# Lists over 128 partitions, ranks in two parts, unrolled scatters and attention loops, and a four-head mask carried as bits

**Trace summary.** How to read it: one execution, slowest core, us unless ns; L and a number is a source line. 1 busy time by engine, 2 the same in 40 slices (tenths; PEclk the granted TensorE clock), 3 DMA queues, 4 the chain that set the end, 5 groups by cost and what they waited for, 6 DMA issues and landing times. The chain is left out here.

```text
span 10055.8 us, 144831 instructions
## 1 busy us (share of the span) xinstructions
PE 6109.4 (61%) x35637; PEld 3938.2 (39%) x35637; DVE 5459.0 (54%) x17908; ACT 2977.3 (30%) x7270; POOL 6420.8 (64%) x6186
## 2 busy tenths in 40 slices
PE   0000000943389920577777477777369999989798
PEld 0000000941145510355555355555235555544566
DVE  8884001942222200577777577777458787777222
ACT  0000000421122200233333133333146666666111
POOL 0688887887767776677777577777556666555000
PEclk9999999976689965798888688888655555555899
DMA  3111221210010000344445344444131111277000
GB/s 107 24 19 19 23 23 22 47 23 3 3 25 2 2 2 4 70 102 102 102 102 95 54 103 102 102 102 98 15 17 11 11 11 11 10 10 9 19 0 26
DMA packets 630176, 410.37 MB, mean 41 GB/s; under 512 B 455885, under 2 KB 558050, under 8 KB 629872
## 3 DMA queue, kind: packets, MB, share of 16 engines
q0 software_dynamic: 224384, 308.31, 20.6%
q1 hardware_dynamic: 367856, 81.73, 5.0%
q10 hardware_dynamic: 37632, 17.48, 0.7%
HBM read 345.99 MB, written 55.67 MB: 40 GB/s over the span
## 5 line engine op out<-in xcount | busy, mean ns | idle before, releaser
L671 POOL DMA_INDIRECT G<-tab_gat,pay x2048 | 2038.6, 995 | 705.6 <-issue 606.5
L380 POOL DMA_INDIRECT pay_sorted<-sl_row,sl_pos x1874 | 2054.4, 1096 | 560.9 <-issue 558.8
L671 POOL DMA_INDIRECT G<-tab_rt,pay x1216 | 1153.9, 949 | 795.4 <-PE pU L746 481.1
L380 POOL DMA_INDIRECT attr_sorted<-sl_row,sl_pos x850 | 1121.8, 1320 | 252.9 <-issue 252.9
L742 PE MATMUL pU<-G,PM 128*128 128x257 f32 x4096 | 1262.7, 461 | 3.6 <-DVE acc L990 3.5
L705 PE MATMUL pW<-aT,sel 12*128 12x512 bf16 (+1 forms) x1728 | 937.4, 542 | 292.2 <-DVE e L975 192.1
L742 PEld LDWEIGHTS pU<-G,PM 128*128 128x128 f32 x4096 | 881.6, 226 | 209.6 <-issue 20.7
L707 PE MATMUL pW<-low,Nm 128*128 128x128 bf16 x6912 | 945.6, 283 | 0.0
L893 DVE TENSOR_TENSOR_SCAN running<-pW,half 128x256 f32<-128x256 f32 x1216 | 739.9, 669 | 169.1 <-issue 154.3
L1053 DVE BATCH_NORM_STATS2 st<-X 128x6 f32<-128x256 f32 x192 | 63.1, 411 | 1351.8 <-PEq L112 1351.8
L707 PEld LDWEIGHTS pW<-low,Nm 128*128 128x128 bf16 x6912 | 535.1, 120 | 661.9 <-issue 661.9
(11 more groups left out here) (265 smaller groups left out, 11212.1 us busy)
## 6 DMA issues: line engine op xcount, KB each, us to landing
G<-tab_gat,pay POOLq DMA_INDIRECT x2048, 2.8
pay_sorted<-sl_row,sl_pos POOLq DMA_INDIRECT x1874, 2.1
G<-tab_rt,pay POOLq DMA_INDIRECT x1216
attr_sorted<-zattr SPq DMA_DIRECT2D x1, 16896.0 KB
rows<-attr_sorted ACTq DMA_DIRECT2D x256, 66.0 KB
attr_sorted<-sl_row,sl_pos POOLq DMA_INDIRECT x850, 2.8
sl_row<-in_edge_attr_dram SPq DMA_DIRECT2D x50, 265.6 KB
tab_gat<-rows SPq DMA_DIRECT2D x24, 518.0 KB, 3.8
```

Source lines behind the costliest of these rows:

```text
L380: pool.indirect_dma_start(out=out, out_offset=bass.IndirectOffsetOnAxis(ap=s["pos"][0:pp, j, k:k + 1], axis=0), in_=s["row"][0:pp, j, k, : ...
L671: pool.indirect_dma_start(out=G[:, j, k, :], out_offset=None, in_=table, in_offset=bass.IndirectOffsetOnAxis(ap=pay[:, g, k, 0:1], axis=0))\
```

**Starting point.**

| what | us |
|---|---|
| median of three executions | 10051.23 |
| the profiled execution | 10057.84, span 10055.8 |
| first scatter of list 0 | 304.9 |
| first scatter of list 1 | 1707.4 |
| entries of list 1 loaded for the first attention layer | 4156.0 |
| entries of list 2 loaded for the four-head layer | 7336.3 |
| last pass of the experts begins | 9334 |
| POOL, PE and DVE busy in the span | 6420.8, 6109.4, 5459.0 |

**Computes.**

```python
x = x + L0_gnn(layernorm(x), stack([src, dst]), edge_attr_32)   # segment sums of relu(edge_attr @ W) by src, then small matmuls
x = x + L0_ffn(layernorm(x))                                    # 6 experts of three 256-wide layers, top 2
x = x + L1_gnn(layernorm(x), src, dst)                          # two one-head attention layers over dst
x = x + L1_ffn(layernorm(x), edge_index)                        # four-head attention over edge_index gives the router, then 4 experts

def attention(h, src, dst):                                     # one head; the four-head layer is the same for each head
    e = leaky_relu(el[src] + er[dst], 0.2)
    ex = exp(e - segment_max(e, dst)[dst])
    alpha = ex / segment_sum(ex, dst)[dst]
    return segment_sum(h[src] * alpha[:, None], dst)
```

**Change tried.** The lists are laid over 128 partitions (832 columns for lists 0 and 1, padded), all three sorts are one stage, and the ranks of list 0 are made in two parts, of which the first covers 208 columns; its scatters may start after that part. Target zeroing is issued ahead of the other fills, and the statistics of the first layer norm move into this stage. List 1 and 2 scatters read the positions and entries where the sort left them, without SyncE's copies and without loops, and their columns are dealt out anew. The loops of all attention layers are written out. In the four-head layer the mask becomes 16 more rows (seven bits of the node number, a padding bit and their complements) in the transposed scores, so one matrix product of each head adds scores and mask; one reduction takes all four maxima from the matrix product's result, and the three parts of each split value go through one product and are added afterwards.

```diff
-EP, ET = 125, 850
+EM = E0 // P
+EL = E0 - EM * P
+ET = 832
+AC = 16
+AR = 4
+EARLY = 208
 E1 = 131072
...
+                for n in range(2):
+                    pool.memset(key[:, n, EM:ET], 8191).then_inc(s_pad, 1)
+                last = pool.to_reg(NG0 * GE - 1)
+                pool.wait_ge(s_zero, 16)
+                for c in range(NC):
+                    j = c % AR
+                    pool.wait_ge(ld[j], 16 * (c // AR + 1) + (16 if c == NC - 1 else 0))
+                    pool.wait_ge(s_lo, c + 1)
+                    if c == 0:
+                        pool.wait_ge(s_pos0, 1)
+                    if c == EARLY // AC:
+                        pool.wait_ge(s_pos0, 2)
+                    for k in range(AC):
+                        t = c * AC + k
+                        pool.indirect_dma_start(
+                            out=self.attr_sorted, out_offset=bass.IndirectOffsetOnAxis(ap=pos0[:, t:t + 1], axis=0),
+                            in_=rows[:, j, k, :], in_offset=None,
+                            bounds_check=last, oob_is_err=False).then_inc(done[j], 16)
...
+                spread(0, i["src"])
+                sp.wait_ge(s_pad, 2)
+                rest(0, i["src"])
+                sp.dma_start(*self.repeated(self.attr_sorted, self.zattr[:, :])).then_inc(s_zero, 16)
+                for c in range(AR):
+                    chunk(c)
+                spread(1, i["dst"])
+                rest(1, i["dst"])
+                for to, r in ((key[:, 2, :], 1), (oth[:, :], 0)):
+                    sp.dma_start(to, i["L1_ffn_edge_index"][r].rearrange("(p t) -> p t", p=P)).then_inc(s_key[2], 16)
+                filled = self.fill(sp)
+                for c in range(AR, NC):
+                    chunk(c)
...
+                            b = t * STEP + u
+                            c.n = start + 4 * b
+                            c(v.tensor_scalar(mm, hh, self.iota[:, bass.ds(b, 1)], None, ALU.is_equal))
+                            c(v.tensor_tensor_scan(rk, mm, zero[:, lo:hi_], base[:, bass.ds(b, 1)], ALU.add, ALU.add))
+                            if keep:
+                                v.tensor_scalar(base[:, bass.ds(b, 1)], rank[:, hi_ - 1:hi_], 0.0, None, ALU.add)\
+                                    .then_inc(s_c, 1)
+                            else:
+                                v.tensor_scalar(tiny[:, :], self.rowid[:, :], 0.0, None, ALU.add).then_inc(s_c, 1)
+                            c.n = c.n + 1
+                            c(v.copy_predicated(posf[:, lo:hi_], mm.bitcast(U16), rk))
...
+                    if g == 0:
+                        c(v.tensor_scalar(m2, kk, P - 1, None, ALU.bitwise_and))
+                        v.tensor_copy(lo0[:, :], m2).then_inc(s_lo0, 1)
...
-                    c(v.tensor_scalar(pf, zz, float(ng * GE + 1), None, ALU.add))
-                    start = c.n
-                    with dve.Fori(0, NB // STEP) as t:
-                        for u in range(STEP):
-                            b = t * STEP + u
-                            c.n = start + 4 * b
-                            c(v.tensor_scalar(mm, hh, self.iota[0:pp, bass.ds(b, 1)], None, ALU.is_equal))
-                            c(v.tensor_tensor_scan(rk, mm, zz, base[0:pp, bass.ds(b, 1)], ALU.add, ALU.add))
-                            v.tensor_scalar(tiny[:, :], self.rowid[:, :], 0.0, None, ALU.add).then_inc(s_c, 1)
-                            c.n = c.n + 1
-                            c(v.copy_predicated(pf, mm.bitcast(U16), rk))
-                    c.n = start + 4 * NB
-                    c(v.tensor_scalar(self.pos[g][0:pp, :], pf, -1.0, None, ALU.add))
+                    c(v.tensor_scalar(posf[:, 0:cc], zero[:, 0:cc], float(ng * GE + 1), None, ALU.add))
+                    if g == 0:
+                        for n, (a, z) in enumerate(((0, EARLY), (EARLY, ET))):
+                            ranks(a, z, n == 0)
+                            v.tensor_scalar(pos0[:, a:z], posf[:, a:z], -1.0, None, ALU.add).then_inc(s_pos0, 1)
+                            dve.wait_ge(s_pos0, n + 1)
+                    else:
+                        ranks(0, cc, False)
+                        c(v.tensor_scalar(self.pos[g][:, :], posf[:, 0:cc], -1.0, None, ALU.add))
...
+                        c(v.tensor_scalar(m2, kk, P - 1, None, ALU.bitwise_and))
+                        c(v.tensor_copy(self.pay[g][:, :, 1].bitcast(F32), m2))
+                        src = key[:, 0, 0:cc] if g == 1 else oth[:, :]
+                        c(v.tensor_scalar(self.pay[g][:, :, 0], src, N - 1, None, ALU.min))
+                dve.wait_ge(self.s_x, 16 * 9)
+                self.stats(dve, c, st, dl, var, s_var, s_std)
...
+        issued = [0, 0]
+        for n in range(hi - lo):
+            j = n // AHEAD % 2
+            if n % AHEAD == 0 and issued[j]:
+                pool.wait_ge(done[j], 16 * issued[j])
+            issued[j] += 1
+            pool.indirect_dma_start(
+                out=out, out_offset=bass.IndirectOffsetOnAxis(ap=self.pos[g][:, lo + n:lo + n + 1], axis=0),
+                in_=self.pay[g][:, lo + n, :], in_offset=None,
+                bounds_check=last, oob_is_err=False).then_inc(done[j], 16)
...
-        def turn(i):
-            for j in range(2):
-                pool.wait_ge(s["loaded"][j], (i + 1) * loads)
-                self.hold(pool, s["held_by"], s["held"], 2 * i + j)
-                for k in range(sc):
-                    pool.indirect_dma_start(
-                        out=out, out_offset=bass.IndirectOffsetOnAxis(ap=s["pos"][0:pp, j, k:k + 1], axis=0),
-                        in_=s["row"][0:pp, j, k, :], in_offset=None,
-                        bounds_check=last, oob_is_err=False).then_inc(s["done"][j], 16)
...
-    def iteration(it, first=None):
+    for it in range(-most, n - least):
         for ahead, part in parts:
-            if first is None:
-                g = it + ahead
...
-    for it in range(-most, 2 * RING):
-        iteration(it)
-    with eng.Fori(2, n // RING - 1) as t:
-        for j in range(RING):
-            iteration(None, (t, j))
-    for it in range(n - RING, n - least):
-        iteration(it)
...
+        aT = sb("aT", [ROWS, 2, K * P], BF16)
...
+                    pe.wait_ge(s_bits, g + 1)
+                parts = G[:, j, :, SP0:RW].bitcast(BF16)
+                for k in range(K):
+                    ins = nc.tensor.transpose(pA[:, k * P:(k + 1) * P], parts[:, k, 0:ROWS], self.identb[:, :])
...
-                        nc.tensor.transpose(pT[:, k * P:(k + 1) * P], Nm[:, j, k, :], self.identb[:, :])
...
-                for h in range(H):
-                    if one:
-                        if g_ge(g, 2):
-                            pe.wait_ge(s_e, g - 1)
-                    elif g_ge(g, 1):
-                        pe.wait_ge(s_max, (g - 1) * H + h + 1)
-                    w = pW[j % 2 if one else h]
-                    nc.tensor.matmul(w[:, :], sel[:, h, :], aT[:, j % 2, :], start=True, stop=False)
...
+                    nc.tensor.matmul(w[:, :], sel[:, 0, :], aT[:, j % 2, :], start=True, stop=False)
                     for k in range(K):
                         ins = nc.tensor.matmul(w[:, k * P:(k + 1) * P], Nm[:, j, k, :], low[:, :],
                                                start=False, stop=(k == K - 1))
...
+                    nc.tensor.matmul(pT[:, :], sel[:, H, :], aT[:, j % 2, :], start=True, stop=True).then_inc(s_near, 1)
+                    if g_ge(g, 1):
+                        pe.wait_ge(s_max, g)
+                    for h in range(H):
+                        ins = nc.tensor.matmul(pW[:, h, :], sel[:, h, :], aT[:, j % 2, :], start=True, stop=True)
                     ins.then_inc(s_W, 1)
...
-                    for q in range(3):
-                        ins = nc.tensor.matmul(pL[:, k, :, :].rearrange("p a h -> p (a h)"),
-                                               ST[:, j % 4, k * P:(k + 1) * P],
-                                               tabs[:, j % 2, q, :, :].rearrange("p a h -> p (a h)"),
-                                               start=(q == 0), stop=(q == 2))
+                    ins = nc.tensor.matmul(pL[:, k, :, :].rearrange("p q a -> p (q a)"), ST[:, j % 4, k * P:(k + 1) * P],
+                                           tabs[:, j % 2, :, :, :].rearrange("p q a h -> p (q a h)"), start=True, stop=True)
...
-                        for q in range(3):
-                            ins = nc.tensor.matmul(u[:, 0:F], S[:, j % 4, k, :], pfs[:, j % 2, q, k, :],
-                                                   start=(k == 0 and q == 0), stop=(k == K - 1 and q == 2))
+                        ins = nc.tensor.matmul(u[:, 0:3 * F], S[:, j % 4, k, :], pfs[:, j % 2, k, :, :].rearrange("p q f -> p (q f)"),
+                                               start=(k == 0), stop=(k == K - 1))
...
+            def node_bits(g, j, turn):
+                if g_ge(g, RING):
```

(82 more changed lines are left out.)

402 lines of the change are left out of this document (194 added, 208 removed).

**Outcome.** Faster: a run takes 8.4% less time than it did.

The changed kernel takes 9,205.59 us (median; 9,202.15 to 9,208.68) where the kernel before takes 10,053.19 us on the same chip. The ratio is 0.9158, with a 95% interval of 0.9142 to 0.9173.

The account below looks back on a forecast made before the run. GpSimd was taken to bound the kernel column by column up to the first attention layer, and TensorE, then VectorE, the four-head layer. 10,051 - 430 + 75 - 290 gave about 9,405 us, range 9,230 to 9,610 us.

Parts of the forecast that it names:

- the price of a column: Before the first attention layer: lists 1 and 2, 1,520 columns at 1.40 us, 2,190 us instead of 2,449; list 0, 1,350 instead of 1,400.
- The start of list 0: In the sort stage: list 0's scatters start after one count and a quarter of the ranking, at 165 us instead of 305.
- The four-head layer: Without mask products VectorE bounds it instead of TensorE: 5.5 us a group instead of 6.6, 330 us less 40 for the bits.
- Writing out: In the one-head layers, bound by GpSimd's gathers: writing the loops out gives nothing.
- The feared stall on loading instructions: Written-out code stalls engines 1 us per group (816), 0.2 us per scatter; longer ranking slows GpSimd: 10,300 us; slower 0.04.
- The columns moved behind the first attention layer: Between the first attention layer and the four-head layer: the moved columns cost back about 75 us.

**Why the prediction was too high.**

**The main cause of the time** is the number of rows that one scatter moves: 128, which 16 divides, instead of 125. The kernel before laid lists 0 and 1 over 125 partitions, and each of their 1,700 scatters took 1.19 us where nothing disturbed it; over 128 partitions a scatter takes 0.97 us. With 128 rows put into the scatters of the kernel before, and nothing else changed, it took 0.9644 of its time, a gain of 358 us of the 848. With 125 rows put back into the changed kernel it took 9,580.7 us, 353 us more (by ratios to the kernel before on the same chip). So this cause is shown from both sides.

**The step that failed** is the price of a column. The prediction took 1.40 us for a column of lists 1 and 2 and 1.62 us for one of list 0, read from means over scatters of 125 rows, or of 125 and 128 rows together, and carried them over to 128 rows. They came to 1.35 us (2,056 us for 1,520 columns, stage starts included, where the forecast had 1.44 with them) and 1.44 us (1,202 us for 832). That is some 150 us on list 0 and 132 us on the lists behind it, together more than the whole miss of 199 us. With 125 rows in the changed kernel, both stretches came out where the forecast had put them: 1,375 us against 1,365, and 2,216 us against 2,190. The trace of the kernel before had it in sight: one line of code, with two row counts, and behind its one mean of 1.10 us single scatters of 1.20 and 0.97 us, by the list they belong to. These two are one of list 1 and one of list 2 (start us, us, ...):

```profile
2866.56 1.20 POOL L380 DMA_INDIRECT pay_sorted<-sl_row,sl_pos  x1 [0.30 <-issue]
...
3419.30 0.97 POOL L380 DMA_INDIRECT pay_sorted<-sl_row,sl_pos  x1 [0.30 <-issue]
```

**The start of list 0** was right: 161.9 us against a forecast of 165. With its ranks made in one part the kernel took 9,308.0 us, 80 us more, so the split is worth that much.

**The four-head layer** had the right mechanism and a gain that was 77 us too large. The forecast of 5.5 us a group was right (5.45 us in a steady stretch), though it was taken between bounds and not added up, so some of that is luck. What was wrong is the group of before: 6.6 us came from dividing the whole stretch of 1,999 us by 304 groups, which counts the load of the entries ahead of the layer and the small stages behind it. The gathers' own busy time and waits without that load (1153.9 + 795.4 - 32.8 us) give 6.30 us. So 304 x 0.85 less the 41 us that the gathers wait for the bits is 217 us, and 213 us came. That TensorE was the bound and VectorE took over is shown: with the mask products and scans back, loops written out, a group took 6.17 us with TensorE 98% busy, with the bits kept and only the scans back 5.80 us with VectorE 90% busy, and as changed 5.45 us. With the whole body of before put back, its loops written out, the changed kernel took 158 us more.

**Writing out** the loops was said to give the one-head layers nothing, and there it gave nothing that counts: from first to last gather they take 1,341 and 1,338 us before and 1,334 and 1,337 us after. For the four-head layer the prediction has no term for it, and there the traces show one. In the kernel before VectorE stands idle for 154 us at the turns of its loop; with the same body written out in the changed kernel these gaps are gone, and the layer's gathers take 1,872 us instead of 1,917 (1,930 on the same chip as the 1,872, in the kernel before with 128 rows). Some 45 to 58 us of the 213 us may be put down to it, from traces alone: no run changed the loops and nothing else. The feared stall on loading instructions did not come, as the one-head layers show. Its own prices, 1 us for each of 816 groups and 0.2 us for each of 2,688 scatters, would moreover add up to some 1,350 us on top of 9,405, and not to the 10,300 us that the prediction named.

**The columns moved behind the first attention layer** cost 84 us against 75. Dealing them out as before left the kernel's time where it was (ratio 0.9143, overlapping 0.9158), so the dealing itself is worth nothing that these runs show.

**What stays open** is how the gain outside the three tested parts divides. Rows (358 us), ranks in two parts (80 us) and the four-head body (158 us) leave some 250 us of the 848. The traces put 45 to 58 us of it on the written-out loops of the four-head layer, an estimated 45 us on 36 columns fewer (at 0.97 + 0.30 us each) and some 55 us on the stretch without SyncE's copies and waits. The first scatter would begin about 40 us earlier even with the ranks in one part, and with the columns dealt out as before the stretch from the first attention layer to the four-head layer is 56 us shorter than in the kernel before with 128 rows. No run takes these apart.

**What to carry to other kernels.**

When a mean lies over shapes that differ, split it by shape before carrying it to a new shape; three rows in 128 were worth 0.22 us in each of 1,700 scatters. Divide a layer's time by its rounds only after taking the load ahead of it and the work behind it out. Where one engine issues nearly everything, as GpSimd does here for over 8 of 9 ms, look first at the price of one issue and at the stretches in which it waits. Moving its work between stages that it already fills changed nothing that shows; putting some of it where it had waited brought the four-head layer some 30 us forward. Idle time that an engine has every eight groups, with nothing that it waits for, is the turn of a loop; a mean over the whole layer hides it.

**What the runs showed of the hardware.**

**Row counts of indirect DMAs.** GpSimd's time for one scatter was 0.97 us for 128 rows, 0.99 for 126, 1.19 for 125, 1.31 for 124, 1.41 for 123 and 2.55 us for 127: it goes with the largest divisor of the count up to 16 (16, 14, 5, 4, 3 and 1). Leaving out a single row makes a scatter 2.6 times as dear, and 32 rows still cost 0.87 us. The Trainium skill, "DMA: Bandwidth & Descriptors", section "Why a DMA increments its semaphore by 16 and not by 1", says that a DMA is spread over the largest number of engines, up to 16, that divides the sizes of the slowest dimensions (other than those of size 1) of both its sides, and gives 127 partitions as a case with one engine; it names an exception for some direct copies issued from GpSimd. The trace agrees with the rule for these indirect ones: the order of these times is that of the engines so counted. The page has no such times for GpSimd, and that they come from the number of engines was not measured.

**Scans beside scatters.** In the trace of the changed kernel a scatter that begins while VectorE scans two operands in SBUF takes 1.92 us (median of 148) instead of 0.97 and ends 0.77 us after the scan, wherever in the scan it began; one that begins inside the predicated copy, which reads one of its inputs from PSUM, takes 0.97 us (median of 98). The Trainium skill, "SBUF — State Buffer", section "SBUF: two separate sides", names VectorE instructions with two SBUF inputs among those that hold the ports they share with GpSimd. The trace agrees; no run here removed the scans.

**Turns of rolled loops.** In the four-head layer of the kernel before VectorE is idle for 2.9 to 4.3 us at 25 turns of its loop and for 8.0 to 8.9 us at the last nine. With the same body written out the gaps are gone, and the layer is 45 to 58 us shorter. Why the late turns cost more is not shown.
